# Who writes the mask under the attention scores: TensorE by a matmul, or ScalarE into the bank

**Profiler page.** One profiled execution on the slowest core, in us unless ns is written; L12 is line 12 of the kernel. 1 busy time (PEld: TensorE's weight loads), 2 busy tenths in 40 slices (PEclk: granted clock), 3 DMA queues, 4 the chain that ended last, 5 costly groups with the idle time before them and its releaser, 6 DMA issues. The chain is left out here.

```text
span 1383.5 us, 34559 instructions
## 1 busy us (share of the span) xinstructions
PE 1274.6 (92%) x11122; PEld 1146.3 (83%) x11122; DVE 911.0 (66%) x2932; ACT 647.8 (47%) x1524; POOL 509.4 (37%) x709
## 2 busy tenths in 40 slices
PE   5899999999979889999999999999999987999994
PEld 4888988988978778888888888888888876888883
DVE  4685585674664567777776777777777666655548
ACT  3544334344333244555555555555555563555540
POOL 3242241242242332443344334433444361333335
PEclk9999999999999899999999999999999999999997
DMA  8599400000000254555555555455546243333359
GB/s 197 129 231 243 116 0 0 0 0 0 0 22 12 74 151 106 149 132 128 138 130 127 131 136 135 119 132 136 137 122 161 63 127 97 106 101 100 103 136 248
DMA packets 131263, 151.39 MB, mean 109 GB/s; under 512 B 41108, under 2 KB 111109, under 8 KB 131157
## 3 DMA queue, kind: packets, MB, share of 16 engines
q1 hardware_dynamic: 124436, 134.55, 40.0%
q0 software_dynamic: 6160, 15.69, 3.3%
q10 hardware_dynamic: 576, 0.07, 0.0%
HBM read 79.27 MB, written 45.82 MB: 90 GB/s over the span
## 5 line engine op out<-in xcount | busy, mean ns | idle before, releaser
L2173 DVE CUSTOM_DVE_ANT_0 junk<-psum,biasq 112x375 f32<-112x375 f32 x512 | 272.0, 543 | 131.5 <-issue 109.7
L1643 ACT ACTIVATE pr<-psum 125x448 f32<-125x448 f32 x384 | 206.0, 546 | 79.3 <-PE psum L1141 73.5
L1141 PE MATMUL psum<-qst,kst 97*125 97x224 f32 x768 | 223.2, 351 | 0.0
L1121 PE MATMUL psum<-kst,qst 96*112 96x376 f32 x512 | 185.8, 375 | 15.1 <-DVE smax L2173 14.6
L1141 PEld LDWEIGHTS psum<-qst,kst 97*125 97x125 f32 x768 | 145.3, 189 | 6.7
L1136 PE MATMUL psum<-flagk,negbig 125*125 125x448 bf16 x384 | 138.1, 360 | 0.0
L715 POOL TENSOR_TENSOR rs<-rs,neg_half 112x1 f32<-112x1 f32 x32 | 18.2, 570 | 302.4 <-DVE rs L2086 302.4
L1121 PEld LDWEIGHTS psum<-kst,qst 96*112 96x112 f32 x512 | 88.6, 177 | 44.1 <-DVE smax L2173 40.0
L839 POOL DMA_INDIRECT routed_y<-yb,yrow x61 | 58.6, 961 | 122.8 <-ACT yb L1820 115.2
L1155 PE MATMUL psum<-pr,vaug 125*32 125x112 f32 x3072 | 94.5, 263 | 0.0
L1155 PEld LDWEIGHTS psum<-pr,vaug 125*32 125x32 f32 x3072 | 70.8, 110 | 15.6 <-issue 11.1
(11 more groups left out here) (319 smaller groups left out, 3525.7 us busy)
## 6 DMA issues: line engine op xcount, KB each, us to landing
kst<-khi SPq DMA_DIRECT2D x64, 376.0 KB, 4.4
routed_h<-in_route_pad SPq DMA_DIRECT2D x6, 3640.0 KB
kst<-klo SPq DMA_DIRECT2D x32, 376.0 KB, 6.1
ctxT<-in_ctxT SPq DMA_DIRECT2D x32, 375.0 KB
hblk<-routed_h SPq DMA_DIRECT2D x61, 130.0 KB
qst<-qhi SPq DMA_DIRECT2D x128, 56.0 KB, 2.2
stage<-in_e SPq DMA_DIRECT2D x21, 256.0 KB, 3.8
maskq<-in_mask SPq DMA_DIRECT2D x32, 164.1 KB
```

Of the source, the lines that this page charges most:

```text
L1121: pe.matmul(bank[max_bank(n, hd)][0:T, 0:S2E], head(qst[par][0:ROWS], hd), pair(kst[par][0:ROWS], hd // 2), start=True, stop=True).then_in ...
L1141: mm = pe.matmul(bank[q % 3][0:KP, cols(i, 2 * T)], pair(kst[par], n)[:, cols(q // HPB, KP)], both(qst[par], n), start=False, stop=True, s ...
L1643: nc.scalar.activation(pr[q % PROBS][:].rearrange("k i q -> k (i q)"), bank[q % 3][0:KP, 0:GT], ACT.Exp, scale=1.0 / HD ** 0.5).then_inc(s ...
L2173: nc.vector.tensor_tensor_reduce(out=junk[:, hd % 2, :], in0=bank[max_bank(n, hd)][0:T, 0:S2], in1=biasq[:, par, :], scale=1.0, scalar=-3e ...
```

**Timings so far.**

| | before |
|---|---|
| time, median of 3 | 1368.1 us |
| span of the profiled execution | 1383.5 us |
| TensorE matmuls busy | 1274.6 us (92%) |
| VectorE busy | 911.0 us (66%) |
| ScalarE busy | 647.8 us (47%) |
| mask matmuls (L1136) | 384, 138.1 us listed |
| score matmuls (L1141) | 768, 223.2 us listed |
| exponentials (L1643) | 384, 206.0 us |
| products for the maxima (L1121) | 512, 185.8 us listed |
| their reductions on VectorE (L2173) | 512, 272.0 us |

**Task.**

```python
Q = split(jnp.einsum('bsd,ed->bse', query, wq))
K = split(jnp.einsum('bsd,ed->bse', key, wk))
V = split(jnp.einsum('bsd,ed->bse', value, wv))
scores = jnp.einsum('bhqd,bhkd->bhqk', Q, K) / np.sqrt(hd)
scores = jnp.where(mask[:, None, :, :] == 1, jnp.float32(-1000000000.0), scores)
attn = jax.nn.softmax(scores, axis=-1)
out = jnp.einsum('bhqk,bhkd->bhqd', attn, V)
```

**Modification.** In slots 3 to 10 of each row ScalarE copies the flags, scaled by -2^40, into the bank, and TensorE's two score matmuls add to what is there. ScalarE issues this copy right behind the exponential of the slot two before. TensorE waits for it in place of the exponential. Slots 0, 1, 2 and 11 keep the matmul.

```diff
+WRITTEN = range(3, 11)
...
                 if q == 0:
                     pe.wait_ge(s2["negm_in"], 16 * (b + 1))
                     pe.wait_ge(s2["flags"], b + 1)
+                if q in WRITTEN:
+                    pe.wait_ge(s["cmask"], G * len(LEVELS) + len(WRITTEN) * b + q - WRITTEN[0] + 1)
+                    return
                 pe.wait_ge(s2["exp"], SLOTS * b + q + 1)
                 flags = flagk[:, par, q // HPB, :].unsqueeze(1).broadcast_to([KP, HPB, T])
                 pe.matmul(bank[q % 3][0:KP, 0:GT], negbig[:], flags, start=True, stop=False, skip_group_check=True)
...
+            def write_mask(t, par, q):
+
+                b = t * RB + par
+                if q == WRITTEN[0]:
+                    act.wait_ge(s2["flags"], b + 1)
+                act.wait_ge(s2["exp"], SLOTS * b + q + 1)
+                flags = flagk[:, par, q // HPB, :].unsqueeze(1).broadcast_to([KP, HPB, T])
+                nc.scalar.activation(bank[q % 3][0:KP, 0:GT].rearrange("k (i q) -> k i q", i=HPB), flags, ACT.Copy, scale=-BIG).then_inc(s["cmask"], 1)
...
                     exponentials(t, par, q)
+                    if q + 2 in WRITTEN:
+                        write_mask(t, par, q + 2)
                     if q == 1 and not first:
                         copy_pv(*prev)
```

**Outcome.** About level: a run takes 0.29% less time than it did.

The kernel after takes 1365.7 us (median of 15), the kernel before 1369.6 us (median of 15, timed again beside it). The ratio is 0.9971, with a 95% interval of 0.9962 to 0.998: faster by about 4 us, where 26 us were forecast. The time lies above the range.

What follows compares the result with a forecast made beforehand. The prediction took TensorE to bound the cross-attention loop: 1368.1 us, less 29 us saved in slots 6 to 10, plus 3 us for delayed ScalarE copies, gives 1342 us, with an 80% range of 1325 to 1360 us.

Steps and rivals of the forecast that it cites:

- TensorE sets the pace: In the cross-attention loop TensorE is busy 583.78 of 600 us, ScalarE only 331.37, so TensorE bounds the loop.
- a mask matmul holds it for 0.18 us: Each mask matmul taken off TensorE frees about 0.18 us, not the 0.35 us listed; eight a row make 1.44 us.
- the writes take 0.54 us: ScalarE's eight 125x448 mask writes a row take about 0.54 us each, 4.3 us a row.
- most are done before TensorE wants them: Each mask write is issued two slots ahead, so most finish before TensorE needs them.
- the 0.54 us of slots 3 to 5: Three savings of 0.18 us in slots 3 to 5, expected to turn into more waiting of TensorE for VectorE.
- The delay of ScalarE's other copies: Mask writes delay ScalarE's other copies by 0.1 us a row, 3 us in all.
- The savings of slots 6 to 10: Slots 6 to 10 save 5 x 0.18 = 0.9 us a row, 29 us in all, behind TensorE work that never waits.
- The gain of a row was multiplied by 32: Over 32 batch rows, 0.9 us saved a row was taken as 29 us, 0.1 us delay as 3 us.
- 1.5 us a row of waits for VectorE: In slots 0 to 7 TensorE, computing score products for the maxima, waits for VectorE 29.2 + 9.6 us in 500 us.

**Why the prediction missed.**

The prediction was 1342 us, 26 us less than before; the kernel took 1365.7 us, about 4 us less. The main cause is one position in ScalarE's order: a mask write stands ahead of a copy that TensorE waits for, which costs 0.47 us in each row of the loop. (The loop goes through 32 batch rows. Each row is worked through in 12 slots; ScalarE writes the mask of slots 3 to 10, and `onT` is the transposed attention output of the row before, which ScalarE copies in slot 6 for TensorE's output projection in slot 7.)

The prediction rightly held that TensorE sets the pace, that a mask matmul holds it for 0.18 us, that the writes take 0.54 us and that most are done before TensorE wants them: between the first and the last row TensorE never waits for one. Of the 0.54 us of slots 3 to 5, which it gave up to the wait for VectorE, 0.09 us a row came through, so that was nearly right. These steps failed:

- **The delay of ScalarE's other copies was put at 0.1 us a row. It is 0.47 us, and this is the main cause of the small gain.** In slot 6 ScalarE writes the mask of slot 8 before it copies `onT`, for which TensorE's output projection waits. The write was given two slots of lead for its own reader; what it pushed back in ScalarE's order was not looked at. With only the order of these two swapped the kernel took 1353.2 us in place of 1365.7, and a row 18.16 us in place of 18.63. With the mask of slots 3 to 10 left out altogether it took 1353.6 us, so this one position was the whole measurable cost of the writes within a row of the loop.
- **The savings of slots 6 to 10 were all counted, 5 x 0.18 us, as work behind which TensorE waits for nobody.** Slot 7 gave nothing. It holds one product for VectorE's maxima, and the distance from the transpose to the output projection stayed at 1.11 us without the mask matmul. TensorE's saving alone, with no cost on ScalarE, measured 0.80 us a row of the 1.44: 0.18 to 0.20 in each of slots 6, 8 and 9, 0.14 in 10, 0.18 in 3, -0.07 in 4 and 5, none in 7. So slots 6 to 10 gave about 0.7 us in place of 0.9. That the total of 0.80 equals the sum of the prediction (0.9 less 0.1) is luck: what slot 3 gave made up for part of what slots 7 and 10 did not. That slots 4 and 5 are paced by VectorE is shown by two kernels with reductions of 0.35 us in place of 0.54: there the same removal gave 1.10 us a row, 0.21 of it in slots 4 and 5. With the mask written in slots 3 to 5 alone the time did not move (ratio 1.0007, 0.9993 to 1.002).
- **The gain of a row was multiplied by 32.** For the kernel after that would be 0.33 x 32 = 10.6 us, and for the one with the copy first 0.80 x 32 = 25.6 us; measured were 4 and 17.5 us. The first and the last rows of the cross-attention did not follow the loop. The table splits the spans at the negation of the row maxima, which ScalarE does once a row.

| stretch, us | before, traced again | after | copy of onT first |
|---|---|---|---|
| start to first row | 493.9 | 492.2 | 493.0 |
| first four rows | 82.7 | 84.8 | 83.9 |
| next 27 rows | 510.5 | 501.6 | 489.7 |
| from there to the end | 283.2 | 284.7 | 287.3 |

The 27 rows gained 8.9 us, 0.33 us each, and 3.6 us were given back in the first four rows and behind the loop. (The two spans differ by 7.0 us, the medians of the times by 4: single traces are not exact to these few us.) In the last row, which also converts expert weights on ScalarE, this engine ran from one piece to the next, and TensorE waited for its writes five times, 2.8 us in all. Its timeline in the kernel after:

```profile
1086.37 0.61 ACT L1647 ACTIVATE pr<-psum 125x448 f32<-125x448 f32 x1
1086.81 0.61 ACT L1656 ACTIVATE psum<-flagk 125x448 f32<-125x448 bf16 x1
1087.27 0.68 ACT L1688 CAST e_hi<-stage 128x512 fp32r<-128x512 f32 x1
1087.78 0.61 ACT L1647 ACTIVATE pr<-psum 125x448 f32<-125x448 f32 x1
1088.22 0.62 ACT L1656 ACTIVATE psum<-flagk 125x448 f32<-125x448 bf16 x1
1088.68 0.69 ACT L1688 CAST e_hi<-stage 128x512 fp32r<-128x512 f32 x1
```

A slot takes 1.41 us here (1086.37 to 1087.78), and 0.95 us without the write in the new trace of the kernel before:

```profile
1094.19 0.61 ACT L1643 ACTIVATE pr<-psum 125x448 f32<-125x448 f32 x1
1094.63 0.69 ACT L1675 CAST e_hi<-stage 128x512 fp32r<-128x512 f32 x1
1095.14 0.62 ACT L1643 ACTIVATE pr<-psum 125x448 f32<-125x448 f32 x1
```

ScalarE's first activation of the expert blocks came 71.9 us after the last negation, against 70.7 us before and 70.7 us with the mask left out, so 1.2 of the 1.5 us behind the loop come from the writes. The first row of the attention grew from 21.1 to 23.4 us. There TensorE waited for the writes three times, 2.1 us in all. But the row also grew, to 22.4 us, in the kernel that leaves the mask out and loads ScalarE with nothing: the mean granted clock over this row fell from 0.92 to 0.85 in both kernels, that is from 3.4 to 6.8 us at 1.2 GHz and the rest at 2.4 GHz. From this, 3.4 us at half speed, an estimated 1.7 us at most is the clock's; the two causes were not separated. The kernel with the copy first loses 4.1 us behind the loop, 0.9 of them ahead of that first activation. No edit touches the work behind it, for which the eight traces took 212.6 to 216.7 us, the two of the unchanged kernel 212.6 and 213.9; where the other 3.1 us come from is not shown.

The trace that the prediction rested on was itself of a long execution. The prediction read 1.5 us a row of waits for VectorE from it, by adding 29.2 us of idle weight loads and 9.6 us of idle matmuls. These overlap, so its rows give 29.2 us in 25.6 rows, 1.14 us a row, and a second trace of the unchanged kernel gives 0.52 us. That did not change the terms of the sum. But the spans of the first trace and of the kernel after differ by 20 us, where the times differ by 4.

On the size of one matmul: starts of neighbours put it at 0.18 to 0.20 us in three slots. The Trainium skill, in "TensorE: Matmul & The Clock Gate", section "Step-by-step: what each phase is for", says that a stream of matmuls costs its columns in cycles, with the drain of one hidden under the next. By that, 448 columns at 2.4 GHz would be an estimated 0.187 us, and the traces agree (granted clock 1.00 from 560 to 1060 us).

**What to carry to other kernels.**

Work moved to an engine with idle time costs what stands behind it in that engine's order. Ask of each new instruction not only whether it is ready for its own reader, but which instruction it now precedes and who waits for that one; here one swap of two neighbours was worth 12.5 us, three times the gain of the change. A saving on the engine that sets the pace counts only in the stretches in which it waits for nobody, so price it slot by slot. When the span of a trace lies well above the median of the timings, trace again before reading waits from it. And do not add the idle times of weight loads and of matmuls before the same product: they overlap, and the sum here made a wait of 0.47 us a row look like 0.70.

**What the runs showed of the hardware.**

ScalarE's copy from bf16 flags in SBUF into a PSUM bank took 549 ns for 125x448, its exponential of the same shape from PSUM into SBUF 548 ns. The Trainium skill, in "ScalarE: Activation LUTs", section "Step-by-step: what each stage is for", says that ScalarE reaches PSUM faster than SBUF as a destination. These two rows, which differ in source and function too, show no such difference at this size.
